# A graph layer on one core: one gathered tile of 32 per iteration picked by 0/1 products on TensorE

**Profiler page.** How to read it: one execution, slowest core, us unless ns; L and a number is a source line. 1 busy time by engine, 2 the same in 40 slices (tenths; PEclk the granted TensorE clock), 3 DMA queues, 4 the chain that set the end, 5 groups by cost and what they waited for, 6 DMA issues and landing times.

```text
span 2014.1 us, 47833 instructions
## 1 busy us (share of the span) xinstructions
PE 1544.4 (77%) x16198; PEld 942.1 (47%) x16198; DVE 977.5 (49%) x2232; ACT 418.5 (21%) x836; POOL 1491.1 (74%) x1627
## 2 busy tenths in 40 slices
PE   6887787886877778868768787787777887776875
PEld 3444454454544545535445455454444454444543
DVE  4444444444444444444444444444444444444443
ACT  4222222222221222222222122222222222222121
POOL 4777777777777777777777777777777777777774
PEclk8888889789888897898898878988889789789787
DMA  8222222222222222222222222222222222222222
GB/s 230 58 61 57 59 58 59 57 60 57 59 58 59 57 60 58 57 60 57 59 58 59 57 60 57 59 58 59 57 60 57 59 58 59 57 60 57 59 58 100
DMA packets 111252, 128.24 MB, mean 64 GB/s; under 512 B 70786, under 2 KB 83362, under 8 KB 111108
## 3 DMA queue, kind: packets, MB, share of 16 engines
q0 software_dynamic: 50336, 102.64, 19.7%
q1 hardware_dynamic: 60324, 25.34, 4.8%
q10 hardware_dynamic: 576, 0.05, 0.0%
HBM read 121.47 MB, written 6.43 MB: 64 GB/s over the span
## 4 chain that ended last, share of the span: by engine, by line
POOL 71%; issue 25%; POOLq 1%; DMA 1%; PE 1%; SPq 1%; DVE 0%; ACT 0%; DVEq 0%; ACTq 0%
POOL rows L530 71%; DMA x_sb<-in_x 1%; POOLq L525 1%; POOLq L527 0%; POOLq L535 0%; SPq L246 0%; DMA node_table<-tab_sb 0%; SPq L236 0%; PE pss L750 0%; DVE bn L388 0%; DMA rows<-node_table,src_in 0%; PE psw L728 0%; DVE group_stats L439 0%; PE psw L456 0%; SPq L240 0%
## 5 line engine op out<-in xcount | busy, mean ns | idle before, releaser
L530 POOL DMA_INDIRECT rows<-node_table,src_in x1563 | 1475.3, 944 | 486.6 <-issue 486.6
L750 PE MATMUL pss<-msgs,onehot 128*32 128x64 f32 (+1 forms) x12544 | 336.1, 254 | 432.2 <-DVE msgs L655 430.6
L750 PEld LDWEIGHTS pss<-msgs,onehot 128*32 128x32 f32 x12544 | 264.3, 120 | 676.4 <-DVE msgs L655 659.3
L728 PE MATMUL psw<-a_bd,h 128*128 128x256 f32 x1568 | 564.4, 494 | 3.4
L653 DVE TENSOR_TENSOR msgs<-rows,psw 128x256 f32<-128x256 f32 x392 | 165.0, 421 | 797.6 <-DMA rows<-node_table,src_in 787.6
L655 DVE TENSOR_TENSOR msgs<-rows,psw 128x768 f32<-128x768 f32 x392 | 371.3, 947 | 0.0
L728 PEld LDWEIGHTS psw<-a_bd,h 128*128 128x128 f32 x1568 | 326.8, 231 | 86.2 <-issue 25.9
L565 ACT ACTIVATE h<-ps,b_sb 128x512 f32<-128x512 f32 x196 | 134.8, 688 | 996.7 <-PE ps L718 996.7
L712 PE MATMUL ps<-ef_in,a_bd 16*128 16x512 f32 x392 | 241.7, 698 | 12.1 <-DMA ef_in<-in_efT 10.4
L718 PE MATMUL ps<-h,a_bd 128*128 128x512 f32 x392 | 246.5, 716 | 0.9 <-ACT h L565 0.9
L671 DVE TENSOR_TENSOR xT_sb<-xT_sb,psx 128x32 f32 x784 | 145.9, 186 | 199.9 <-DVE xT_sb L671 157.3
(11 more groups left out here) (60 smaller groups left out, 138.5 us busy)
## 6 DMA issues: line engine op xcount, KB each, us to landing
rows<-node_table,src_in POOLq DMA_INDIRECT x1563
ef_in<-in_efT SPq DMA_DIRECT2D x98, 64.0 KB
xT_sb<-in_xT SPq DMA_DIRECT2D x7, 448.0 KB, 8.2
x_sb<-in_x SPq DMA_DIRECT2D x7, 448.0 KB, 7.4
attr_in<-in_attr SPq DMA_DIRECT2D x98, 32.0 KB
out_T<-xT_sb SPq DMA_DIRECT2D x1, 3136.0 KB, 8.8
node_table<-tab_sb SPq DMA_DIRECT2D x7, 256.0 KB, 3.9
src_in<-in_src SPq DMA_DIRECT2D x100, 8.0 KB, 1.6
```

Of the source, the lines that this page charges most:

```text
L530: pool.indirect_dma_start(out=rows[:, QT * p + t, :], out_offset=None, in_=table, in_offset=bass.IndirectOffsetOnAxis(ap=src_in[:, b, at:a ...
L728: last = nc.tensor.matmul(psw[:, p % SLOTS, 2 * i:2 * i + 2].rearrange("p b c d e -> p (b c d e)"), h2[:, b, h, (2 * half + i) * P:(2 * ha ...
L750: last = nc.tensor.matmul(to, onehot[:, o, QT * half + w, c, :], moving, start=(half == 0 and c == 0), stop=(half == 1 and c == 3), skip_g ...
```

**Timings so far.**

| | us |
|---|---|
| median of 3 runs | 2016.88 (2015.19 to 2016.98) |
| the profiled execution, its own time | 2015.93 |
| its span, first to last instruction | 2014.1 |
| PE busy | 1544.4 (77%) |
| DVE busy | 977.5 (49%) |
| ACT busy | 418.5 (21%) |
| POOL busy | 1491.1 (74%) |

**Computes.**

```python
h = jnp.maximum(_layernorm(x, axis=-1), 0.0)
s = h[:, :32] @ W_up_s * inv                      # 32 scalars a node
v = einsum('nui,uw->nwi', h[:, 32:].reshape(n, 32, 3), W_up_v) * inv
w0, w1, w2, w3 = split(silu(silu(edge_feats @ A1 + b1) @ A2 + b2) @ A3, 4)
ss, vs = s[src], v[src]                           # the gather
y_s, y_v = edge_attrs[:, :1], edge_attrs[:, 1:4]
mji = concat([ss*y_s*w0, dot(vs, y_v)/R3*w3, ss*y_v*w1, vs*y_s*w2])
message = segment_sum(mji, dst) / 10.0            # the scatter
out = x + concat([ms @ W_out_s, mv @ W_out_v]) * inv2
```

**Change tried.** In every iteration but the last, the 32nd tile (`PICK_SLOT`, tile 3 of quad 7) is no longer gathered by POOL. Its rows are picked from the table in SBUF: for each of the 49 table tiles a 128x128 block says which of the 128 edges has its sender in that tile and at which row; the block (stationary) times the table tile (moving) adds that tile's rows to the pick, and the 49 products together give all 128 rows.

- SP loads the 128 sender numbers of that tile, the same row into all partitions (`picks_in`), one DMA an iteration, an iteration ahead.
- DVE makes the 49 blocks in 6 comparisons (`pick_blocks`, five of 8 tiles and one of 9) into `x_sb`, after the messages of quads 1 to 6.
- PE multiplies them in quads 0 to 5 (`pick_rows`), into 128 further columns of the oct's bank of `pss`: octs 0, 1 and 2 each hold a part of the sum. In an even quad the picks follow the scatter, in an odd one they precede it.
- ACT copies 384 columns instead of 256 for octs 0 to 2, and DVE adds the three parts into tile 31 of `rows` before the messages of quads 5 and 7 (`place_picked`).

```diff
+PICK_SLOT = QT * QB - 1
+PICK_STEPS = 6
+PICK_BLOCKS = [NT * c // PICK_STEPS for c in range(PICK_STEPS + 1)]
...
+def quad_gathers(p):
+    return QT - 1 if QT * (p + 1) - 1 == PICK_SLOT else QT
...
-        sums = sb("sums", [P, 2, CH])
+        sums = sb("sums", [P, 2, CH + F])
...
+        pick = x_sb
+        node_ps = psx[:, 1, W + HT * W:W + HT * W + NT]
...
+                    dve.tensor_copy(node_ps, node_i[:, :])
                     dve.tensor_copy(iota_ps, iota_i[:, :]).then_inc(rounds_step, 1)
...
+                    def load_picks(j):
+                        sp.dma_start(picks_in[:, :], picks[bass.ds(j, 1), :].broadcast_to([P, P])).then_inc(picks_loaded, 16)
+                    load_picks(0)
...
+                    sp.wait_ge(pick_ready, PICK_STEPS)
+                    load_picks(1)
                     with sp.Fori(0, NJ - 1) as j:
...
+                        sp.wait_ge(pick_ready, j * PICK_STEPS + 2 * PICK_STEPS)
+                        load_picks(j + 2)
...
                         for p in range(QB):
-                            gather(j, p)
+                            gather(j, p, quad_gathers(p))
...
+                        cols = CH + F if picks and o < PICK_STEPS // 2 else CH
+                        if cols > CH:
+                            act.wait_ge(picked, j * 2 + (1 if o == 2 else 0) + PICKED_CREDIT)
+                        act.activation(sums[:, o % 2, 0:cols], pss[:, o % 2, 0:cols], ACT.Copy).then_inc(sums_copied, 1)
...
+                    def pick_blocks(j, c):
+                        if c == 0:
+                            dve.wait_ge(picks_loaded, j * 16 + 16)
+                        n = slice(PICK_BLOCKS[c], PICK_BLOCKS[c + 1])
+                        nt = PICK_BLOCKS[c + 1] - PICK_BLOCKS[c]
+                        dve.tensor_tensor(pick[:, n, :], picks_in[:, :].unsqueeze(1).broadcast_to([P, nt, P]),
+                                          node_ps[:, n].unsqueeze(2).broadcast_to([P, nt, P]),
+                                          ALU.is_equal).then_inc(pick_ready, 1)
+                    def place_picked(j, n):
+                        dve.wait_ge(sums_copied, j * OCTS + 2 + n + SUMS_CREDIT)
+                        dve.wait_ge(picked, j * 2 + n + PICKED_CREDIT)
+                        so_far = rows[:, PICK_SLOT, :] if n else sums[:, 1, CH:CH + F]
+                        dve.tensor_tensor(rows[:, PICK_SLOT, :], so_far, sums[:, 0, CH:CH + F],
+                                          ALU.add).then_inc(picked, 1)
+                        if n:
+                            dve.wait_ge(picked, j * 2 + 2 + PICKED_CREDIT)
...
+                            if not last and p in (QB - 3, QB - 1):
+                                place_picked(j, (p - QB + 3) // 2)
...
+                            if not last and 1 <= p <= PICK_STEPS:
+                                dve.wait_ge(pick_used, j * PICK_STEPS + p)
+                                pick_blocks(j + 1, p - 1)
...
+                    def pick_rows(j, p):
+                        pe.wait_ge(pick_ready, j * PICK_STEPS + p + 1)
+                        o = p // 2
+                        for t in range(PICK_BLOCKS[p], PICK_BLOCKS[p + 1]):
+                            last = nc.tensor.matmul(pss[:, o % 2, CH:CH + F], pick[:, t, :], tab_sb[:, t, :],
+                                                    start=False, stop=(p % 2 == 1 and t == PICK_BLOCKS[p + 1] - 1),
+                                                    skip_group_check=True)
+                        last.then_inc(pick_used, 1)
...
-                            scatter(j, p)
+                            if half == 0:
+                                scatter(j, p)
+                            if not last and p < PICK_STEPS:
+                                pick_rows(j, p)
+                            if half == 1:
+                                scatter(j, p)
```

More of the change, by code:

```diff
@@ L203, in gnn_layer_kernel @@
         src_again = sem("src_again")
+        picks_loaded = sem("picks_loaded")
+        pick_ready = sem("pick_ready")
+        pick_used = sem("pick_used")
+        picked = sem("picked")
         slots_claimed = sem("slots_claimed")
@@ L221, in gnn_layer_kernel @@
         out_stored = sem("out_stored")
-        round_sems = [round_step, *ef_loaded, *attr_loaded, *src_loaded, *gathered, src_again, slots_claimed, l1_done, h1_ready, l2_done,
+        round_sems = [round_step, *ef_loaded, *attr_loaded, *src_loaded, *gathered, src_again, picks_loaded, pick_ready, pick_used, picked, slots_claimed, l1_done, h1_ready, l2_done,
                       h2_ready, w_ready, msgs_ready, rel_ready, eq_ready, onehot_ready, scatter_done, sums_copied, sums_turned, turned_copied, out_ready,
@@ L510, in _ @@
                             load_attr(j + 1, b)
+                        sp.wait_ge(pick_ready, j * PICK_STEPS + 2 * PICK_STEPS)
+                        load_picks(j + 2)
                     for p in range(QB):
-                        sp.wait_ge(gathered[p], (NJ - 1) * 16 * QT + 16 * quad_tiles(p))
+                        sp.wait_ge(gathered[p], (NJ - 1) * 16 * quad_gathers(p) + 16 * quad_tiles(p))
                     for b in range(BODY):
@@ L541, in _ @@
                     for p in range(QB):
-                        pool.wait_ge(gathered[p], (NJ - 1) * 16 * QT + 16 * quad_tiles(p))
+                        pool.wait_ge(gathered[p], (NJ - 1) * 16 * quad_gathers(p) + 16 * quad_tiles(p))
                     pool.dma_reset()
@@ L584, in iteration @@
                             if before:
-                                copy_sums(j, o - 1)
+                                copy_sums(j, o - 1, not last)
                             if not (last and o + 2 >= OCTS):
@@ L643, in scale @@
                             ALU.mult).then_inc(onehot_ready, 1)
+                    def pick_blocks(j, c):
[14 more added lines that the diff above has]
+                            dve.wait_ge(picked, j * 2 + 2 + PICKED_CREDIT)
                     def messages(j, p, tiles):
-                        dve.wait_ge(gathered[p], j * 16 * QT + 16 * tiles)
+                        dve.wait_ge(gathered[p], j * 16 * quad_gathers(p) + 16 * tiles)
                         dve.wait_ge(w_ready, j * QB + p + 1 + W_CREDIT)
@@ L682, in iteration @@
                                     add_window(j, n + i)
-                            messages(j, p, quad_tiles(p) if last else QT)
+                            if not last and p in (QB - 3, QB - 1):
+                                place_picked(j, (p - QB + 3) // 2)
+                            messages(j, p, quad_tiles(p) if last else quad_gathers(p))
+                            if not last and 1 <= p <= PICK_STEPS:
+                                dve.wait_ge(pick_used, j * PICK_STEPS + p)
+                                pick_blocks(j + 1, p - 1)
                             if ahead and p % 2 == 0:
@@ L692, in _ @@
                     scale(0, 0)
+                    for c in range(PICK_STEPS):
+                        pick_blocks(0, c)
                     iteration(0, first=True)
@@ L830 @@
     tiles = lambda a: np.ascontiguousarray(octs(a).reshape(NB, TILES, P, -1).transpose(0, 2, 1, 3).reshape(NB, P, -1))
+    senders = tiles(np.pad(src, (0, pad)))
+    picks = senders.reshape(NJ, BODY, P, TILES)[:, PICK_SLOT // TILES, :, PICK_SLOT % TILES]
     arrays = {
@@ L833 @@
         "xT": np.ascontiguousarray(x_pad[:, FEATURES].T),
-        "src": tiles(np.pad(src, (0, pad))),
+        "src": senders,
+        "picks": np.pad(picks, ((0, 1), (0, 0))),
         "dst": tiles(dst_pad),
```

19 lines of the change are left out of this document (12 added, 7 removed).

**Predicted.** POOL's gathers were taken to bound the kernel at 1.2486 us each; 48 fewer save 59.9 us, so the execution goes from 2015.93 to 1956.0, plus 0.95 for the median: 1957.0 us, range 1952 to 1985.

**Outcome.** New time over old: 0.9708, so faster.

The changed kernel takes 1957.24 us (median of 4 runs, 1956.29 to 1958.26), the kernel before 2016.34 in the same comparison: the ratio is 0.9708, 95% interval 0.9691 to 0.9724. 1957.0 was predicted. The profiled execution has a span of 1954.4 us; 1954.2 was worked out.

The account below looks back on a forecast made before the run.

Parts of the forecast that it names:

- What bounds the kernel: Whole loop: POOL's gathers set the pace, 1.2486 us each, 39.95 us an iteration of 32, never held up by other engines.
- The removed gathers: POOL: one gather fewer in each of 48 iterations saves 48 x 1.2486 = 59.9 us, if POOL stays the pace.
- The 8 us allowed for that: POOL: allowance of 5 ns on 1515 gathers, should a gather cost more when VectorE and TensorE are busier.
- The price of a product: TensorE: each 128x128 float32 product of the picks takes 0.223 us, 49 of them 10.9 us an iteration.
- The sum: TensorE an iteration: 25.6 us old work plus 10.9 of picks, 36.5 against POOL's 38.7, 2.2 us to spare.
- rival A: TensorE: clock stays 0.85 with the picks, 42.9 us an iteration makes it the pace; 2155 us, slower; chance 7%.
- The predicted 0.943 or more: TensorE's mean clock: 36.5/38.7 = 0.943 is the point below which TensorE rather than POOL decides the time.
- rival B: TensorE a little late: low clock behind quads 6 and 7 exceeds the 2.2 us to spare; about 1981 us; chance 7%.
- rival D: TensorE: weight loads don't hide, 0.61 us a product, 55.3 us an iteration, about 2750 us; chance 1%.
- 30.8 of 38.7, hidden: VectorE an iteration: 19.6 + 3.2 + 7.4 + 0.6 = 30.8 us, with comparisons and additions, hidden under POOL's 38.7.
- The new waits, start and end: Waits for picks' products, ACT's copies and SP's loads cost nothing while TensorE keeps up; start and end 0, bounds -0.5 to +1.
- rival C: POOL's wait moves elsewhere, such as late sender numbers behind SP's new wait; time stays at 2017 us; chance 3%.

**Why the prediction was right.**

**What bounds the kernel.** Right, and shown from both sides: POOL at 1.2486 us a gather before and after, the gain gone when the gathers are back, and four gathers fewer than 32 giving 4 x 48 x 1.2486 = 240 us once TensorE's products are out of the way (2015.56 - 1775.71 = 239.9).

**The removed gathers.** 59.9 us worked out, 59.7 us in the spans. A gather costs its issue step, 0.944 + 0.305; it did not depend on what the other engines do: the mean of the first part is 944 or 945 ns in all runs. The 8 us allowed for that were not needed.

**TensorE.** The price of a product was right: 0.223 us by the earlier trace rows, 0.223 by the slope of the run with twice the products. The sum was 36.5 us; 36.0 was measured. Three scatters of the run with twice the products, where TensorE never pauses, show where the half microsecond lies:

```profile
704.12 0.76 PE L811 MATMUL pss<-msgs,onehot 128*32 128x128 f32 x32
...
710.48 0.76 PE L811 MATMUL pss<-msgs,onehot 128*32 128x128 f32 x32
...
723.85 0.76 PE L811 MATMUL pss<-msgs,onehot 128*32 128x128 f32 x32
```

The pair of quads without picks takes 6.36 us, where the prediction had 6.4. A pair with 32 products takes 13.37, 0.13 less than 6.36 + 32 x 0.223: some of the old work takes less beside them. The margin was 2.7 us instead of 2.2.

**The clock (rival A).** The mechanism put against it was right. Clock and pauses go together in the loops of all runs: few products 0.86, the gathers back 0.94, the picks 0.97, twelve more 1.00, 28 gathers 1.00. A TensorE that is late loses its pauses, and gets the full clock back. The predicted 0.943 or more was met (0.96 over the span). Rival A's way of pricing stands: the same sum gives 2332 us for twice the products, against 2335.52. That it is decided by the mean clock alone was too simple, since the clock answers to the load. What rival B describes did happen, in 24 of 44 iterations, but without its cost: B needs a loss beyond the room to spare, a slow group of eight products lost 1.5 us (3.43 against 1.89), and POOL waited for messages 0.9 us in all.

**Weight loads (rival D).** Out: the pairs of load and product pass at 0.11 us in the loop, as in the setup. The Trainium skill (TensorE: Matmul & The Clock Gate, Part 3, "What overlaps and what doesn't") ties the overlap to different row groups; no run here agrees for blocks that use the whole array.

**VectorE.** The terms were right (comparison 1.22 us and 1.35, addition 0.28, wait for gathered rows 315 us where 330 was said). The conclusion "30.8 of 38.7, hidden" was right, too, but not all of the 7.9 us of room that it suggests is there: 7.4 us more made the kernel 5% slower than the changed one (2050.77 against 1957.24). What the sum leaves out are waits that go in a circle between TensorE and VectorE, and TensorE's lower clock behind its own.

**The new waits, start and end (rival C).** No cost, as said: of the 471.9 us ahead of the gathers 471.0 are "issue", and no gather waits for its numbers. The move of the comparisons shows that their place doesn't matter at this load.

**What to carry to other kernels.**

When one queue's issue steps set the time, removing a step is worth exactly that step, as long as the work put in its place fits beside it on every other engine; test the fit by adding a known amount of work to one engine at a time. Room on an engine is not quite pace minus work: with VectorE's steps at 38.2 of 38.7 us, it and TensorE, which hand work back and forth, waited for each other and lost 2 us an iteration; at 30.8 nothing was lost, and where between the two it begins no run here shows. Work put into TensorE's pauses costs it less than its own length, as the rest then runs at the higher clock.

**What was not expected of the hardware.**

TensorE ran busy for 94% of the span with the picks and 98% with twelve more products, at no cost. Its old work takes 25.1 us an iteration beside the picks (36.0 - 10.9), against 1499.4/1937 x 39.95 = 30.9 us busy in the kernel before: at a clock of 1.00 instead of 0.85 and without pauses, it does the same in four fifths of the time. And the pauses of 2.43 and 0.91 us on TensorE, in the run with the comparisons twice and later, cost more than themselves: the 8 products after them took 1.70 us longer than at the full clock.
